# Copying the transposed exponentials of two heads: one instruction on ScalarE, or one on ScalarE and one on VectorE

## The chip, the cores and the metric

The kernel runs on one core of a Trainium2 chip. Time is the device time of one execution in microseconds. The kernel before ran three times, with a median of 3295.2 us (3294.69 to 3299.05), and once more under the profiler.

## The reference

Four blocks act in turn on 16 sequences of 256 tokens and 128 features, all in fp32. Each has the form `x = x + layernorm(block(layernorm(x)))`:

- a Nystrom attention with 16 heads and 128 landmarks (`_L0_attn_ref`);
- two layers of a local attention (8 heads of 64, windows of 64 tokens with the window before, q and k normalised and rotated) and a gated feed-forward part of 341 hidden features (`_L0_ffn_ref`);
- a causal attention with 16 heads of 8 features and a bias that falls with the distance (`_L1_attn_ref`);
- a mixture of 8 experts of rank 64 of which the best two are used (`_L1_ffn_ref`).

What matters here are the two attentions in the middle. In both, a head's scores become `softmax(scores + mask)`, which is then multiplied by the values:

```python
sim = jnp.where(mask, -jnp.finfo(sim.dtype).max, sim)      # local
attn = jax.nn.softmax(sim, axis=-1)
out = jnp.einsum('bhwij,bhwjd->bhwid', attn, bv)
...
score = jnp.where(causal[None, None, :, :], score, -jnp.inf)   # causal
attn = jax.nn.softmax(score, axis=-1)
out = jnp.einsum('bhqk,bkhd->bqhd', attn, v).reshape(B, S, D)
```

## The kernel before, in words

The program has two parts with a barrier between them. The first does the Nystrom attention for all sequences. The second takes the other blocks, sequence by sequence, in four lanes: lane n works on the sequences n, n + 4, n + 8, n + 12, and has two of the eight banks of PSUM to itself (`both(lane)` is the pair; `b0` and `b1` are its first and second bank). One sequence goes through local attention and feed-forward twice, then the causal attention, then the experts.

For each lane and engine there is a generator (`pe_local`, `act_local`, `dve_local`, `pe_causal` and so on). A `yield` ends a step. `interleave` (line 74) runs all lanes a step at a time, lane 0 first, each lane six steps behind the lane before it, and each engine gets its instructions in that order. So the order on every engine is fixed when the program is built: a round holds one step of each lane, and an instruction that waits holds up whatever lanes come behind it on its engine. Waits are for semaphores by name: `did("act.et0")` counts up when the instruction is done, `at("act.et0")` is what another engine waits for.

Both attentions work on pairs of heads, head 0 of the pair in the lane's first bank and head 1 in the second. One pass is:

- TensorE computes the scores of both heads, for 2 x 128 queries against 128 and 192 or 256 keys (L859, L1221);
- VectorE adds mask or bias, writes the sums to SBUF and keeps the row maxima (`dve_peaks`, L793), and negates the maxima (L1009, L1296);
- ScalarE takes the exponentials, two instructions a head (L951, L1265);
- TensorE transposes them, three squares of 128x128 a head, into the head's bank, 384 columns (L868, L1230), and signals each head on its own (`pe.turned0`, `pe.turned1`);
- the transposed exponentials are copied to SBUF (the tile `et`, or `exp_t[:, c]`), head 0 by ScalarE (L956, L1270) and head 1 by VectorE (L1013, L1300);
- TensorE multiplies them with the values (L877 and L879, L1238). In the causal attention this is done after two passes, c = 0 and 1, and at c = 1 TensorE waits for the copies of c = 0 before it writes the next scores (L1221) into the same banks;
- VectorE divides by the row sums (L1017 and L1019; in the causal attention L1305 and L1310, after ScalarE's copy L1273 and another transpose, L1244).

The local attention has 4 passes in a layer, 2 layers and 16 sequences: 128 passes. The causal one has 8 in each of 16 sequences: 128. In a pass of the local attention the steps are scores and peaks; exponentials; transposes and copies; product and division, so four rounds. In the causal attention they are three rounds a pass and two more after each second one, so eight rounds for two passes. While all four lanes are in the causal attention each round therefore holds one lane's peaks, one lane's exponentials and one lane's copies.

Of the kernel before, what the change touches and what calls it, by code (L numbers as in the profile page):

```python
# [10 lines left out]
ACT = mybir.ActivationFunctionType  # L11
# [18 lines left out]
KEYS = 3 * P  # L30
# [61 lines left out]
def bass_four_blocks(nc, io):  # L92
    n_seq = io["x"].shape[0]
    n_tiles = n_seq * TPS
    pe, act, dve, pool, sp = nc.tensor, nc.scalar, nc.vector, nc.gpsimd, nc.sync
    top = ExitStack()
    with top:
# [4 lines left out]
        psum = top.enter_context(nc.psum_tensor("psum", [P, 2 * LANES, BANK], F32))  # L102
# [9 lines left out]
        def both(lane):  # L112
            return psum[:, 2 * lane:2 * lane + 2, :]
# [694 lines left out]
        def pe_local(lane, layer, here):  # L808
            did, at = seq.of(lane)
            hT = feats[lane]  # L810
            x_q, x_k, t2, squares, ex, et, o_rows, o_turn = b_views(lane)
            b0 = psum[:, 2 * lane, :]
            pe_turn(lane, here)
            yield
            pe.wait_ge(*b_load[layer].all())
            pe.wait_ge(*at("act.feat"))

            def projected(kind, name):
                for i in range(TPS):
                    if kind:  # L820
                        pe.wait_ge(*at(f"act.{'qk'[kind - 1]}{i}"))
                    pe.matmul(psum[:, 2 * lane + i, :], hT[:, i * P:(i + 1) * P], wqkv[layer][:, kind * INNER:(kind + 1) * INNER],  # L822
                              start=True, stop=True).then_inc(*did(f"pe.{name}{i}"))

            def turned(rows, name):
                for i in range(TPS):
                    pe.wait_ge(*at(f"pool.roped_{name}{i}"))
                    for c in range(4):
                        mm = pe.transpose(psum[:, 2 * lane + i, c * P:(c + 1) * P], rows[:, i, c * P:(c + 1) * P], ident[:, :])
                    mm.then_inc(*did(f"pe.{name}_turned{i}"))  # L830

            projected(0, "q")
            yield
            projected(1, "k")
            yield
            yield
            projected(2, "v")
            yield
            yield
            pe.wait_ge(*at("act.v"))  # L840
            pe.wait_ge(*at("dve.v"))
            turned(x_q, "q")
            yield
            yield
            pe.wait_ge(*at("act.q_turned"))
            pe.wait_ge(*at("dve.q_turned"))
            turned(x_k, "k")
            yield
            pe.wait_ge(*at("act.k_turned"))
            pe.wait_ge(*at("dve.k_turned"))  # L850
            pe.wait_ge(*at("pool.gap"))
            for c in range(HEADS_B // 2):

                if c:
                    pe.wait_ge(*at("dve.o"))
                for i, (lo, hi) in enumerate(SPANS_B):
                    for h in range(2):
                        rows = slice(64 * h, 64 * h + 64)
                        mm = pe.matmul(psum[:, 2 * lane + h, lo:hi], q_turn[lane][rows, c, i * P:(i + 1) * P],  # L859
                                       k_turn[lane][rows, c, i * (P - WIN):i * (P - WIN) + hi - lo], start=True, stop=True)  # L860
                        if i:
                            mm.then_inc(*did(f"pe.scored{h}"))
                yield
                yield
                for h in range(2):
                    pe.wait_ge(*at(f"act.exped{h}"))
                    for n in range(3):
                        mm = pe.transpose(psum[:, 2 * lane + h, n * P:(n + 1) * P], ex[:, h, n * P:(n + 1) * P], ident[:, :])  # L868
                    mm.then_inc(*did(f"pe.turned{h}"))
                yield  # L870

                pe.wait_ge(*at("act.et0"))
                pe.wait_ge(*at("dve.et1"))
                for h in range(2):
                    for i in range(TPS):
                        out = b0[:, 65 * (2 * h + i):65 * (2 * h + i) + 65]
                        mm = pe.matmul(out, et[:, h, i * P:(i + 1) * P], values[lane][:, 0, 2 * c + h, :], start=True, stop=(i == 0))  # L877
                        if i:
                            mm = pe.matmul(out, et[:, h, 2 * P:KEYS], values[lane][:, 1, 2 * c + h, :], start=False, stop=True)  # L879
                mm.then_inc(*did("pe.o"))  # L880
                yield
            pe.wait_ge(*at("dve.o"))
            for i in range(TPS):
                for c in range(4):
                    mm = pe.transpose(psum[:, 2 * lane + i, c * P:(c + 1) * P], o_rows[:, i, c * P:(c + 1) * P], ident[:, :])  # L885
                mm.then_inc(*did(f"pe.turned{i}"))
            yield
            pe.wait_ge(*at("act.o_turn"))
            pe.wait_ge(*at("dve.o_turn"))
            for i in range(TPS):  # L890
                for c in range(4):
                    mm = pe.matmul(b0[:, i * P:(i + 1) * P], o_turn[:, c, i * P:(i + 1) * P], wo[layer][:, c, :],  # L892
                                   start=(c == 0), stop=(c == 3))
            mm.then_inc(*did("pe.wo"))
            yield

        def act_local(lane, layer):
# [47 lines left out]
            for c in range(HEADS_B // 2):  # L945
                yield
                for h in range(2):
                    eights = sm[:, 48:64].rearrange("p (i h) -> p h i", i=TPS)[:, 2 * c + h, :]
                    act.wait_ge(*at("dve.negated"))
                    for i, (lo, hi) in enumerate(SPANS_B):  # L950
                        mark = act.activation(ex[:, h, lo:hi], ex[:, h, lo:hi], ACT.Exp, bias=sm[:, 4 + 2 * h + i:5 + 2 * h + i],  # L951
                                              scale=eights[:, i:i + 1])
                    mark.then_inc(*did(f"act.exped{h}"))
                yield
                act.wait_ge(*at("pe.turned0"))
                act.activation(et[:, 0, :], psum[:, 2 * lane, 0:KEYS], ACT.Copy).then_inc(*did("act.et0"))  # L956
                yield
                yield
            act.wait_ge(*at("pe.turned0"))
# [4 lines left out]
        def dve_local(lane, layer, here):  # L964
# [37 lines left out]
            for c in range(HEADS_B // 2):  # L1002
                for h in range(2):
                    dve.wait_ge(*at(f"pe.scored{h}"))
                    dve_peaks(lane, h, SPANS_B, band, ex[:, h, :], sm)
                minus = sm[:, 112:128].rearrange("p (i h) -> p h i", i=TPS)[:, 2 * c:2 * c + 2, :]
                pair = lambda lo: sm[:, lo:lo + 4].rearrange("p (h i) -> p h i", h=2)
                dve.wait_ge(*at("dve.peak1"))
                dve.tensor_tensor(pair(4), pair(0), minus, ALU.mult).then_inc(*did("dve.negated"))  # L1009
                yield  # L1010
                yield
                dve.wait_ge(*at("pe.turned1"))
                dve.tensor_copy(et[:, 1, :], b1[:, 0:KEYS]).then_inc(*did("dve.et1"))  # L1013
                yield
                dve.wait_ge(*at("pe.o"))
                o = b0[:, 0:260].rearrange("p (h i e) -> p h i e", h=2, i=2)
                dve.reciprocal(pair(8), o[:, :, :, HD_B]).then_inc(*did("dve.inv"))  # L1017
                dve.wait_ge(*at("dve.inv"))
                dve.tensor_tensor(o_rows[:, :, c * P:(c + 1) * P].rearrange("p i (h d) -> p h i d", h=2), o[:, :, :, 0:HD_B],  # L1019
                                  bc(pair(8), HD_B), ALU.mult).then_inc(*did("dve.o"))  # L1020
                yield
# [169 lines left out]
        def pe_causal(lane, here):  # L1191
# [18 lines left out]
            for g in range(QUADS):  # L1210
                for c in range(2):

                    if c:
                        pe.wait_ge(*at("act.et0"))
                        pe.wait_ge(*at("dve.et1"))
                    elif g:
                        pe.wait_ge(*at("dve.written"))
                    for i, (lo, hi) in enumerate(SPANS_C):
# [12 lines left out]
                        mm.then_inc(*did(f"pe.turned{h}"))  # L1231
                    yield

                pe.wait_ge(*at("act.et0"))
                pe.wait_ge(*at("dve.et1"))
                for i in range(TPS):
                    for j in range(4):
                        mm = pe.matmul(b0[32 * j:32 * j + 9, i * P:SEQ], c_values[lane][:, i, head_of(g, j), :],  # L1238
# [9 lines left out]
        def act_causal(lane):  # L1248
# [10 lines left out]
            for g in range(QUADS):  # L1259
                for c in range(2):  # L1260
# [5 lines left out]
                                                  scale=1.0)  # L1266
                        mark.then_inc(*did(f"act.exped{h}"))
                    yield
                    act.wait_ge(*at("pe.turned0"))
                    act.activation(exp_t[:, c, 0, :], b0[:, 0:KEYS], ACT.Copy).then_inc(*did("act.et0"))  # L1270
                    yield
                act.wait_ge(*at("pe.pv"))
                act.activation(rows, b0[:, 0:SEQ], ACT.Copy).then_inc(*did("act.rows"))  # L1273
# [3 lines left out]
        def dve_causal(lane, here):  # L1277
# [12 lines left out]
            for g in range(QUADS):  # L1290
                for c in range(2):
# [4 lines left out]
                    dve.tensor_scalar(sm[:, 4:8], sm[:, 0:4], -1.0, None, ALU.mult).then_inc(*did("dve.negated"))  # L1296
                    yield
                    yield
                    dve.wait_ge(*at("pe.turned1"))
                    dve.tensor_copy(exp_t[:, c, 1, :], b1[:, 0:KEYS]).then_inc(*did("dve.et1"))  # L1300
                    yield
                yield
                dve.wait_ge(*at("pe.rows"))
# [299 lines left out]
```

## Time and profile before

| | us |
|---|---|
| median of 3 runs | 3295.2 (3294.69 to 3299.05) |
| profiled execution | 3292.4 |
| its span, first to last instruction | 3291.1 |
| TensorE matmuls busy | 2789.5 (85%) |
| VectorE busy | 2132.8 (65%) |
| ScalarE busy | 1855.4 (56%) |
| GpSimd busy | 1265.5 (38%) |
| mean granted clock of TensorE | 0.933 of full speed |

Busy times are unions over the whole span of the profiled execution. Matmuls overlap each other, so a busy TensorE is not one that works at its peak. DMA is 1.2% of the engines' time and matters little. The second part begins at about 1600 us.

### The profile page before, as it was taken

How to read it: one execution, taken by the hardware profiler on the slowest of the kernel's cores; microseconds unless marked ns; L12 is line 12 of the kernel's file. 1: busy time of each engine (PE TensorE's matmuls, PEld its weight loads, DVE VectorE, ACT ScalarE, POOL GpSimd, SP SyncE). 2: the span in 40 equal slices, each digit the busy share in tenths (PEclk: the TensorE clock that was granted, in tenths of full speed). 3: DMA queues.
4: the chain of work that ended last, by engine and by line, in shares of the span. 5: the costliest groups of instructions: out<-in, count | busy, mean ns of one | idle time of the engine just before them, and what ended most of it. 6: DMA issues, size and time to landing. Idle time of an engine off the chain costs nothing.

```text
span 3291.1 us, 58740 instructions
## 1 busy us (share of the span) xinstructions
PE 2789.5 (85%) x21827; PEld 2204.7 (67%) x21827; DVE 2132.8 (65%) x6799; ACT 1855.4 (56%) x4759; POOL 1265.5 (38%) x1320
## 2 busy tenths in 40 slices
PE   4769999999999999996689876888768998589976
PEld 2348888888888888885367653667546675367754
DVE  4336666666666666664577676676776766766675
ACT  4644554454445544553467665676646766567664
POOL 2434443444334433442746105471044810357200
PEclk9999999999999999998789887998878999799996
DMA  1000000000000000001000000000000000000000
GB/s 30 1 1 1 1 1 1 1 1 1 1 1 1 1 1 1 1 1 61 13 1 1 1 3 10 3 1 1 1 10 4 1 1 1 10 4 1 1 1 7
DMA packets 18909, 15.83 MB, mean 5 GB/s; under 512 B 2880, under 2 KB 17344, under 8 KB 18624
## 3 DMA queue, kind: packets, MB, share of 16 engines
q1 hardware_dynamic: 18624, 12.07, 1.2%
q8 instruction: 173, 2.83, 0.4%
q14 instruction: 112, 0.92, 0.1%
HBM read 9.97 MB, written 2.10 MB: 4 GB/s over the span
## 4 chain that ended last, share of the span: by engine, by line
PE 29%; DVE 14%; ACT 5%; DMA 2%; POOL 1%; issue 1%; SPq 0%; DVEq 0%; POOLq 0%
PE psum L822 5%; DVE work L793 4%; PE psum L1221 3%; PE psum L1110 3%; PE psum L877 2%; PE psum L859 2%; PE psum L892 2%; PE psum L868 2%; PE psum L1230 2%; PE psum L1238 2%; ACT work L951 1%; PE psum L879 1%; DVE small L974 1%; PE psum L885 1%; DVE stream L734 1%
## 5 line engine op out<-in xcount | busy, mean ns | idle before, releaser
L626 POOL TENSOR_TENSOR a_turn<-a_turn,a_raw 128x544 f32<-128x544 f32 (+1 forms) x384 | 442.2, 1162 | 803.8 <-DVE a_raw L559 803.8
L410 PE MATMUL psum<-a_state 128*128 128x136 f32 x3072 | 412.3, 286 | 0.5 <-DVE a_state L565 0.5
L415 PE MATMUL psum<-a_raw 128*128 128x136 f32 x3072 | 405.8, 283 | 6.0 <-DVE a_raw L559 6.0
L415 PEld LDWEIGHTS psum<-a_raw 128*128 128x128 f32 x3072 | 373.7, 190 | 39.9 <-issue 28.1
L410 PEld LDWEIGHTS psum<-a_state 128*128 128x128 f32 x3072 | 379.8, 193 | 29.5 <-issue 28.5
L498 ACT ACTIVATE a_turn<-a_state 128x544 f32<-128x544 f32 (+1 forms) x320 | 181.4, 578 | 352.1 <-DVE a_state L565 350.5
L559 DVE SCALAR_TENSOR_TENSOR a_raw<-a_state,psum 128x544 f32<-128x544 f32 x384 | 275.2, 720 | 111.0 <-PE psum L410 106.6
L565 DVE SCALAR_TENSOR_TENSOR a_state<-psum,a_turn 128x544 f32<-128x544 f32 x320 | 230.0, 722 | 116.6 <-PE psum L415 67.3
L822 PE MATMUL psum<-b_wqkv,feat 128*128 128x512 f32 x384 | 218.6, 699 | 56.3 <-ACT work L908 50.3
L951 ACT ACTIVATE work<-work,small 128x128 f32<-128x128 f32 (+1 forms) x512 | 223.1, 510 | 36.5 <-DVE small L1009 35.7
L764 POOL TENSOR_TENSOR x<-x,stream 128x256 f32<-128x256 f32 x64 | 46.8, 732 | 484.9 <-DVE stream L734 484.9
L793 DVE CUSTOM_DVE_ANT_0 work<-psum,c_bias 128x128 f32<-128x128 f32 (+1 forms) x512 | 152.4, 354 | 93.5 <-PE psum L1221 92.9
L877 PE MATMUL psum<-values,work 128*128 128x65 f32 x1024 | 161.9, 283 | 56.4 <-DVE work L1013 31.8
L1265 ACT ACTIVATE work<-work,small 128x128 f32<-128x128 f32 (+1 forms) x512 | 188.1, 443 | 15.5 <-DVE small L1296 15.2
L877 PEld LDWEIGHTS psum<-values,work 128*128 128x128 f32 x1024 | 143.6, 201 | 76.6 <-issue 44.6
L1053 POOL TENSOR_TENSOR work<-work,b_rope 128x512 f32<-128x512 f32 x128 | 160.0, 1271 | 43.0 <-ACT k_turn L913 43.0
L506 ACT ACTIVATE a_raw<-psum,a_small 128x128 f32<-128x128 f32 x512 | 139.6, 391 | 57.4 <-DVE a_small L582 57.4
L477 ACT ACTIVATE a_raw<-psum,a_small 128x256 f32<-128x256 f32 x256 | 100.5, 475 | 112.0 <-DVE a_small L540 112.0
L822 PEld LDWEIGHTS psum<-b_wqkv,feat 128*128 128x128 f32 x384 | 75.9, 219 | 128.0 <-issue 66.6
L1058 POOL TENSOR_TENSOR work<-work 128x512 f32<-128x512 f32 x128 | 159.9, 1271 | 0.0
L793 DVE CUSTOM_DVE_ANT_0 work<-psum,b_band 128x128 f32<-128x128 f32 (+1 forms) x512 | 134.5, 318 | 37.8 <-PE psum L859 37.4
L1221 PE MATMUL psum<-k_turn,work 32*128 32x128 f32 (+1 forms) x1024 | 124.7, 365 | 37.8 <-ACT work L1270 21.2
(241 smaller groups left out, 6353.2 us busy)
## 6 DMA issues: line engine op xcount, KB each, us to landing
stream<-in_x SPq DMA_DIRECT2D x4, 512.0 KB, 6.4
x<-in_x SPq DMA_DIRECT2D x16, 128.0 KB, 2.1
out<-x SPq DMA_DIRECT2D x16, 128.0 KB, 1.8
b_wqkv<-in_b_wqkv SPq DMA_DIRECT2D x2, 768.0 KB, 5.0
f_w<-in_f_w SPq DMA_DIRECT2D x2, 341.0 KB, 5.7
b_rope<-in_b_rope SPq DMA_DIRECT2D x2, 256.0 KB, 4.3
b_wo<-in_b_wo SPq DMA_DIRECT2D x2, 256.0 KB, 5.6
d_w<-in_d_w SPq DMA_DIRECT2D x2, 256.0 KB, 3.3
```

Of the source, the lines that this page charges most:

```text
L410: mm = pe.matmul(out_of(j), st[:, j, 0:P], st[:, j, :], start=True, stop=True)
L415: mm = pe.matmul(out_of(j), diff[:, j, 0:P], diff[:, j, :], start=True, stop=True)
L498: act.activation(part[:, :, columns], st[:, :, columns], ACT.Copy, scale=3.375 * SIGMA / 2.75).then_inc(*did("act.part"))
L559: dve.scalar_tensor_tensor(out=pairs_of(diff), in0=pairs_of(st[:, :, :]), scalar=-3.5 * s, in1=two[:, :, 0:2 * MW], op0=ALU.mult, op1=ALU. ...
L565: dve.scalar_tensor_tensor(out=pairs_of(st[:, :, :]), in0=two[:, :, 0:2 * MW], scalar=-1.0 / (2.75 * s ** 2), in1=pairs_of(lin), op0=ALU.m ...
L626: pool.tensor_tensor(lin[:, :, columns], part[:, :, columns], diff[:, :, columns], ALU.subtract).then_inc(*did("pool.lin"))
L793: mark = dve.tensor_tensor_reduce(out=ex[:, lo:hi], in0=psum[:, 2 * lane + h, lo:hi], in1=bias[:, lo:hi], scale=1.0, scalar=LOWEST, op0=AL ...
L822: pe.matmul(psum[:, 2 * lane + i, :], hT[:, i * P:(i + 1) * P], wqkv[layer][:, kind * INNER:(kind + 1) * INNER], start=True, stop=True).th ...
L877: mm = pe.matmul(out, et[:, h, i * P:(i + 1) * P], values[lane][:, 0, 2 * c + h, :], start=True, stop=(i == 0))
L951: mark = act.activation(ex[:, h, lo:hi], ex[:, h, lo:hi], ACT.Exp, bias=sm[:, 4 + 2 * h + i:5 + 2 * h + i], scale=eights[:, i:i + 1])
L1221: mm = pe.matmul(psum[:, 2 * lane + h, lo:hi], q_t[part_of, i * P:(i + 1) * P], k_turn[lane][part_of, 2 * (g // 2) + c, 0:hi - lo], start= ...
L1265: mark = act.activation(ex[:, h, lo:hi], ex[:, h, lo:hi], ACT.Exp, bias=sm[:, 4 + 2 * h + i:5 + 2 * h + i], scale=1.0)
```

## The change

One ScalarE instruction reads 384 columns in each of the lane's two banks and writes both heads' part of the SBUF tile, where before ScalarE copied head 0 and VectorE head 1. It waits for the second head's transposes (`pe.turned1`), ScalarE's copy before waited for the first head's. TensorE then waits for one semaphore, `act.et`, in the place of two. VectorE's steps lose the copy and the wait ahead of it; all steps stay in their rounds. The same is done in the local and in the causal attention:

```diff
@@ pe_local
-                pe.wait_ge(*at("act.et0"))
-                pe.wait_ge(*at("dve.et1"))
+                pe.wait_ge(*at("act.et"))
@@ act_local
-                act.wait_ge(*at("pe.turned0"))
-                act.activation(et[:, 0, :], psum[:, 2 * lane, 0:KEYS], ACT.Copy).then_inc(*did("act.et0"))
+                act.wait_ge(*at("pe.turned1"))
+                act.activation(et, both(lane)[:, :, 0:KEYS], ACT.Copy).then_inc(*did("act.et"))
@@ dve_local
-                dve.wait_ge(*at("pe.turned1"))
-                dve.tensor_copy(et[:, 1, :], b1[:, 0:KEYS]).then_inc(*did("dve.et1"))
@@ pe_causal, in both places that wait
-                pe.wait_ge(*at("act.et0"))
-                pe.wait_ge(*at("dve.et1"))
+                pe.wait_ge(*at("act.et"))
@@ act_causal
-                    act.wait_ge(*at("pe.turned0"))
-                    act.activation(exp_t[:, c, 0, :], b0[:, 0:KEYS], ACT.Copy).then_inc(*did("act.et0"))
+                    act.wait_ge(*at("pe.turned1"))
+                    act.activation(exp_t[:, c, :, :], both(lane)[:, :, 0:KEYS], ACT.Copy).then_inc(*did("act.et"))
@@ dve_causal
-                    dve.wait_ge(*at("pe.turned1"))
-                    dve.tensor_copy(exp_t[:, c, 1, :], b1[:, 0:KEYS]).then_inc(*did("dve.et1"))
```

## Rows read from the trace of the kernel before

**Rows 1.** The page's first line, whole span
```profile
span 3291.1 us, 58740 instructions
```

**Rows 2.** The page's part 4: shares of the span in the last-ending chain
```profile
PE 29%; DVE 14%; ACT 5%; DMA 2%; POOL 1%; issue 1%; SPq 0%; DVEq 0%; POOLq 0%
```

**Rows 3.** Busy time by stretches: length, engines' busy us, clock, DMA share, GB/s
```profile
1600.00:3291.00 1691.00, 1379.52 (x9625) 1025.51 (x9624) 1170.39 (x4822) 1085.20 (x2577) 645.08 (x694) 0.89 0.01 3
2100.00:2200.00 100.00, 93.48 (x647) 72.22 (x645) 68.93 (x241) 76.55 (x168) 62.37 (x69) 1.00 0.00 1
...
2300.00:2400.00 100.00, 77.67 (x675) 52.64 (x676) 71.37 (x389) 62.66 (x171) 4.91 (x6) 0.88 0.01 4
```

**Rows 4.** Groups by line and shape, whole span: busy us, mean ns | idle before
```profile
L1013 DVE COPY work<-psum 128x384 f32<-128x384 f32 x128 | 70.3, 550 | 23.3 <-PE psum L868 22.6
L1300 DVE COPY work<-psum 128x384 f32<-128x384 f32 x128 | 69.8, 550 | 11.4 <-PE psum L1230 10.2
...
L1270 ACT ACTIVATE work<-psum 128x384 f32<-128x384 f32 x128 | 61.9, 485 | 65.8 <-PE psum L1230 65.3
...
L1380 ACT ACTIVATE work<-psum 128x1024 f32<-128x1024 f32 x16 | 16.4, 1024 | 0.2
```

**Rows 5.** Waits, 1600 to 3291 us: waited for, total us, times, longest us
```profile
PE psum L1238 <- DVE work L1300: 34.4, 36, 1.7
PE psum L877 <- DVE work L1013: 31.8, 20, 8.6
PE psum L877 <- ACT work L956: 23.9, 16, 5.4
PE psum L1221 <- ACT work L1270: 21.2, 12, 3.0
PE psum L1221 <- DVE work L1300: 16.6, 21, 1.0
PE psum L1238 <- ACT work L1270: 10.8, 4, 3.3
```

**Rows 6.** Timeline, causal attention: start us, length us, instruction [idle before]
```profile
2321.18 0.88 PE L1230 MATMUL psum<-ident,work 128*128 128x128 f32 x6
...
2321.76 0.49 ACT L1270 ACTIVATE work<-psum 128x384 f32<-128x384 f32 x1 [1.58 <-PE psum L1230]
...
2322.15 2.86 ACT L1265 ACTIVATE work<-work,small 128x128 f32<-128x128 f32 x8
...
2323.24 0.55 DVE L1300 COPY work<-psum 128x384 f32<-128x384 f32 x1
...
2323.93 0.84 PE L1238 MATMUL psum<-work,c_values 128*9 128x256 f32 x16 [1.67 <-DVE work L1300]
...
2324.91 0.37 ACT L1273 ACTIVATE work<-psum 128x256 f32<-128x256 f32 x1
...
2331.91 0.49 ACT L1270 ACTIVATE work<-psum 128x384 f32<-128x384 f32 x1 [0.92 <-PE psum L1230]
...
2332.74 0.55 DVE L1300 COPY work<-psum 128x384 f32<-128x384 f32 x1
```

**Rows 7.** Chain of waits in time order: start us, share of it us, work
```profile
2207.17 0.47 DVE work L1013
2207.64 0.60 DVE values L990
...
2323.33 0.47 DVE work L1300
...
2323.93 0.84 PE psum L1238 x16
```

**Rows 8.** Chain of waits, local attention: a ScalarE copy on it
```profile
2109.26 0.39 ACT work L956
```

**Rows 9.** Timeline of TensorE, causal attention: first and last of five bursts
```profile
2342.00 0.84 PE L1238 MATMUL psum<-work,c_values 128*9 128x256 f32 x16 [0.37 <-DVE work L1300]
...
2362.78 0.84 PE L1238 MATMUL psum<-work,c_values 128*9 128x256 f32 x16 [0.82 <-DVE work L1300]
```

More of the change, by code:

```diff
@@ L1232, in pe_causal @@
                     yield
-                pe.wait_ge(*at("act.et0"))
-                pe.wait_ge(*at("dve.et1"))
+                pe.wait_ge(*at("act.et"))
                 for i in range(TPS):
```

## The prediction

> **What bounds the kernel now.** I read the page first: its span, and in its part 4 the chain that ended last [rows 1, 2]. The reader is to see there that the chain names TensorE with 29%, VectorE with 14% and ScalarE with 5% of the span, and little else: it reaches back only to the stage behind the barrier, some 1691 us long. The first stage (the landmark attention, with its own lines) is not touched. Next comes the table by stretches [rows 3]. Over 1600 to 3291 us TensorE is busy 1380 us, VectorE 1170, ScalarE 1085. In a stretch of local attention (2100 to 2200) TensorE is busy 93 of 100 us; in one of causal attention (2300 to 2400) it is 78, with VectorE at 71 and ScalarE at 63. So in the local loop mostly TensorE sets the pace, and in the causal loop no engine is full: the order of the four lanes on each engine does it, every engine taking its lanes' steps in a fixed order.
>
> Third, the waits [rows 5]. Before its second product with the copied exponentials, or the next scores, TensorE was released last by VectorE's copy in 20 + 36 + 21 = 77 cases (31.8 + 34.4 + 16.6 = 83 us of idle time) and by ScalarE's copy in 16 + 12 + 4 = 32 cases (23.9 + 21.2 + 10.8 = 56 us). VectorE's half is the late one more than twice as often. Fourth, the chain of waits in order of time, over the whole stage: I went through it for the pieces of the two VectorE copies. There are 95: in 36 (27 of the local loop, 9 of the causal) VectorE goes on with other work behind the copy, in 59 (10 and 49) TensorE is what follows; one of each kind, with its successor, stands in [rows 7].
>
> **What the change removes.** 128 + 128 copies of 128x384 on VectorE (L1013 and L1300), 550 ns each [rows 4]: 141 us of its 1170. Each holds its successor up by 0.47 us (a copy at 2207.17, the next piece at 2207.64 [rows 7]).
>
> **What it adds.** 256 copies on ScalarE (L1270, and L956 with its like) become 768 wide instead of 384. The trace has no 768-wide copy; it is bounded from below by the 384-wide one, 485 ns, and from above by the activation of 128x1024 over the same pair of banks, 1024 ns [rows 4]. Between these two the slope is 539/640 = 0.84 ns an element, so 485 + 384 x 0.84 = 808 ns, 0.32 us more each, 83 us of ScalarE in all. I take 0.81 us. The even line between the rows speaks for that, and the 1024-wide one already crosses the border between banks.
>
> **What it moves.** ScalarE's wait changes from the first head's transposes to the second's. In [rows 6] the six transposes run from 2321.18 for 0.88 us and ScalarE's copy begins 0.58 us after their start, so the second head is there 0.30 us later. Behind the waiting copy in ScalarE's queue stand the exponentials of the next lane (2322.15 in the same rows), and for those wait the next transposes of that lane on TensorE. No DMA is moved, and neither SP's nor POOL's queue is passed.
>
> **Four terms.**
> A. The 36 copies behind which VectorE goes on: 36 x 0.47 = 17 us come off the chain. What stands behind them had been released already, so I count them in full: -17 us.
> B. The 59 copies that release TensorE. Here not the copy's length counts but how much earlier both halves are there. In [rows 6] the transposes end at 2322.06; one copy of 0.81 us would end at 2322.87, while VectorE, busy with another lane's peaks until 2323.24, ended at 2323.79 and TensorE began at 2323.93: 0.9 us gained. Most are milder. In the second case of the same rows ScalarE's copy begins at 2331.91, so the second head is there at 2332.21 and one copy would end at 2333.02; VectorE's, begun at 2332.74, ended at 2333.29: 0.27 us gained. With that as the typical value, 59 x 0.27 = 16 us. Next late then are ScalarE's own queue and TensorE's turn, which take about half back: -8 us.
> C. The cases in which ScalarE's copy already was last. There are 32 among TensorE's waits, of which 23 are on the chain (one of them in [rows 8]). Each gets 0.32 us longer, and some start 0.30 us later; with 0.4 us each, 23 x 0.4 = +9 us.
> D. ScalarE's longer queue in all other places: 83 us of work in a stage with 1691 - 1085 = 606 us of ScalarE's idle time. Its cover is that idle time, and it fails where the chain runs through ScalarE, which is 5% of 3291 = 165 us of the 1691, a tenth: 83 x 0.1 = +8 us. If the cover were gone everywhere it would be the whole 83.
> The sum is -17 - 8 + 9 + 8 = -8 us against the profiled execution's own 3292.4 us (its span of 3291.1 and 1.3 around it), so 3284. The median of the runs, 3295.2, lies 2.8 us above the profiled one: 3287 us.
>
> A rule speaks against this change. The Trainium skill, TensorEngine Tiling (Array Packing), section PSUM Bottleneck, says to use ScalarE and VectorE both to empty PSUM. The trace agrees for a pair that finds both engines free: two halves side by side take 550 ns [rows 4], one instruction by its estimate 810. By the rule alone the kernel would lose 0.26 us in each of 256 places, at most 67 us. The trace disagrees where it matters, since VectorE mostly isn't free [rows 5, 6]. Its case is the first rival below.
>
> **The rivals.**
> 1. ScalarE becomes the bound in the causal loop: slower. Eight rounds of the four lanes took 20.8 us (the bursts of L1238 at 2342.00 and 2362.78, four intervals [rows 9]). ScalarE's work in them is now eight pairs of exponentials of 1.43 us (2.86 for two), eight copies of 0.49 and four of 0.37 [rows 6]: 16.8 us. With 0.81 for the copies it is 19.4 of 20.8. That is 93%, and there are two places a cycle where a lane's copy follows on its own exponentials with only TensorE's transposes between, so ScalarE must stand still. For it: 1.4 us of slack is little for two stalls. Against it: instructions overlap (an exponential starts 0.39 us after the start of a copy of 0.49 in [rows 6]), so that 0.1 us of each is not real. If it holds, each of the 128 causal copies costs its 0.32 us, 41 us; the local loop then keeps its halves of C and D, 4 + 4, and its part of A and B, 27 x 0.47 = 13 and 10 x 0.27 / 2 = 1: 41 + 8 - 14 = +35, 3330, and with every second causal copy hit +15, 3310. It decides as soon as the cycle passes 20.8.
> 2. No change: 3290 to 3301. In the local loop TensorE is 93% busy, so what VectorE gives back is idle time; in the causal loop the freed 0.47 us turns into a wait for ScalarE. For it: the terms are of the same size with both signs (25 off, 17 on), and half a microsecond saved in one round is easily eaten by an in-order queue in the next. Against it: VectorE holds 14% of the span on the chain [rows 2], more than ScalarE by nearly three.
> 3. The relief is larger: all 95 pieces on the chain, 28.1 us of L1300 and 18.0 of L1013 summed over them, go, with C paid: -46 + 9 = -37, 3258. For it: VectorE's copies stand on the chain far more often than ScalarE's. Against it: B's half that goes back.
> That the change does not do what it says is hardly possible: the loads of both engines move by the instructions' count.
>
> **How the numbers follow.** Forecast (some 5 to 20 us faster, 3275 to 3290) 0.33; rival 2 (3290 to 3301) 0.29; rival 1 (3302 to 3330) 0.28; rival 3 0.10. What a measurement can tell from no change is 0.2%, 6.6 us here. Faster by more than that (below 3288.6): the forecast less 0.02 at its upper edge, and rival 3, 0.41; within: 0.29 + 0.02 = 0.31; slower: 0.28. The likeliest single case gives 3287. The range leaves out rival 3's far half (0.05) and what of rival 1 has more than every second copy hit (0.13): 3264 to 3313, 0.82 inside; the forecast's own range is the one above.
>
> **What would show each step.** The 768-wide copies at 790 to 830 ns each, and VectorE's busy time down by 141 us, show the prices. A: L990 and the peaks of L793 no longer stand behind a copy in the chain. B and C: TensorE's waits for VectorE ahead of L877, L1221 and L1238 vanish, and those for ScalarE rise from 56 us to less than 56 + 83 if the forecast holds, to more if rival 1 does. D: ScalarE's part of the chain grows from 5% by about half a point; if it grows to 8% or more, rival 1 is at work. Bursts of L1238 further apart than 20.8 us over eight undisturbed rounds show the same. If the chain's VectorE share falls and TensorE's idle time does not, it is rival 2. The forecast is wrong if the time is above 3290, or if it falls while the waits for ScalarE have grown by more than those for VectorE have shrunk.

## The result and the profile after

The changed kernel took 3255.8 us in the median of four runs (3253.5 to 3257.3), the kernel before 3296.0 beside it: a ratio of 0.9874, with a 95% interval of 0.9859 to 0.9890, 40 us faster. The forecast said 3287, with a range from 3264: right in direction, too small in size by a factor of five. The number of rival 3, 3258, is the one that came out.

The first lines of the page of the kernel after (span; busy time and share by engine; engines' shares of the span in the chain that ended last):

```profile
span 3256.0 us, 58228 instructions
...
PE 2777.9 (85%) x21827; PEld 2187.6 (67%) x21827; DVE 2026.8 (62%) x6543; ACT 1927.9 (59%) x4759; POOL 1265.0 (39%) x1320
...
PE 28%; DVE 10%; ACT 9%; DMA 2%; POOL 1%; issue 1%; SPq 0%; DVEq 0%; POOLq 0%
```

They answer [rows 1, 2]: the span fell by 35.1 us, VectorE on the chain from 14% to 10%, while ScalarE rose from 5% to 9%. The groups of the two new copies in the kernel after (busy us, mean ns | idle before):

```profile
L1265 ACT ACTIVATE work<-psum 128x768 f32<-128x768 f32 x128 | 101.7, 805 | 55.5 <-PE psum L1226 55.0
L955 ACT ACTIVATE work<-psum 128x768 f32<-128x768 f32 x128 | 101.4, 804 | 51.5 <-PE psum L868 50.6
```

They answer [rows 4]: 805 ns, as priced (808). Busy time of the changed part in the kernel after (columns as in [rows 3]):

```profile
1600.00:3256.00 1656.00, 1368.69 (x9637) 1008.72 (x9635) 1064.92 (x4572) 1160.98 (x2581) 648.54 (x698) 0.90 0.01 3
```

Against [rows 3] VectorE lost 105 us and ScalarE gained 76. The prediction had 141 and 83, counts times durations; the records of neighbouring instructions overlap, so that each copy of 550 ns took only 0.41 us out of VectorE's busy time (105 / 256). TensorE was busy 1379.5 of 1691 us before and 1368.7 of 1656 now: its idle time fell from 311.5 to 287.3, 24 us, and its busy time by 11 (by the pages 11.6 over the whole span, for the same 21827 matmuls). So about a third of the gain is TensorE's own work taking less time, a point taken up below. Waits from 1600 us on, in the kernel after (total us, times, longest us):

```profile
DVE work L793 <- PE psum L1217: 119.3, 113, 3.0
DVE work L793 <- PE psum L859: 69.5, 76, 3.5
...
PE psum L876 <- ACT work L955: 39.7, 35, 5.7
PE psum L1217 <- ACT work L1265: 31.8, 36, 3.2
PE psum L1233 <- ACT work L1265: 30.5, 29, 3.7
```

The last three answer [rows 5]: the 83 us that TensorE waited for VectorE's copies are gone, those for ScalarE rose from 56 to 102, in all 37 us less. The first two turn the tables: VectorE now stands 189 us ahead of its peaks (L793) and waits for TensorE's scores; before it was 93 + 37 us:

```profile
L793 DVE CUSTOM_DVE_ANT_0 work<-psum,c_bias 128x128 f32<-128x128 f32 x256 | 73.8, 288 | 93.5 <-PE psum L1221 92.9
...
L793 DVE CUSTOM_DVE_ANT_0 work<-psum,b_band 128x128 f32<-128x128 f32 x256 | 72.8, 285 | 37.8 <-PE psum L859 37.4
```

(Both are groups of the kernel before.) VectorE is early now where it used to be late.

**The causal loop, before and after.** Here are two successive cycles of eight rounds (four intervals of the bursts of [rows 9]) on one set of four sequences, first in the kernel before:

```profile
2318.90:2342.00 23.10, 20.06 (x184) 13.97 (x185) 15.92 (x90) 15.82 (x44) 0.00 (x0) 0.85 0.01 2
2342.00:2362.80 20.80, 15.70 (x173) 10.67 (x176) 16.02 (x90) 14.26 (x41) 0.73 (x1) 1.00 0.00 1
```

and in the kernel after:

```profile
2302.40:2322.60 20.20, 18.00 (x186) 11.54 (x188) 12.55 (x84) 18.04 (x45) 0.00 (x0) 1.00 0.00 1
2322.60:2342.00 19.40, 16.43 (x170) 10.39 (x170) 12.44 (x82) 17.00 (x42) 0.72 (x1) 1.00 0.01 2
```

In the second cycle ScalarE goes from 14.3 of 20.8 us to 17.0 of 19.4, VectorE from 16.0 to 12.4, and both cycles are shorter. Over all four sets these eight full cycles, two for each, took 176.1 us before and 158.5 after: 17.6 us, half of the 35.1 us by which the span fell. The chain of waits shows who closed the ring, that is the engines that wait for one another in turn and so set the length of a cycle (start us, share of it us, work). Kernel before:

```profile
2342.84 0.90 PE psum L1221 x8
2343.74 0.27 DVE work L793
...
2345.13 0.19 DVE work L793
...
2346.43 0.47 DVE work L1300
2346.90 0.14 issue
2347.03 0.84 PE psum L1238 x16
2347.87 0.91 PE psum L1221 x8
2348.78 0.27 DVE work L793
```

Scores (L1221), in this round two lanes' peaks one behind the other, then another lane's copy (L1300), then the product and the next scores, over and over. The copy is a short piece of the ring, but here it stands in VectorE's queue behind 2.7 us of other lanes' peaks. Kernel after, the same place in the loop:

```profile
2322.59 0.84 PE psum L1233 x16
2323.43 1.51 PE psum L1217 x16
2324.93 0.82 PE psum L1226 x6
2325.76 0.02 issue
2325.78 0.81 ACT work L1265
2326.59 2.76 ACT work L1260 x8
2329.34 0.27 ACT work L1268
2329.61 0.70 ACT work L1265
2330.31 0.04 issue
2330.36 0.92 PE psum L1217 x8
```

Now the ring runs from TensorE through ScalarE's copy and exponentials (L1260); VectorE has no piece in these rows.

### The profile page after: what moved, and what is told of

It reads as the page before. It is cut to its first block, busy times and chain, and to the rows that moved or that the text cites. A ratio compares the mean times of both kernels' runs of the same rounds, so it can differ in the third digit from the quotient of the medians.

```text
span 3256.0 us, 58228 instructions
## 1 busy us (share of the span) xinstructions
PE 2777.9 (85%) x21827; PEld 2187.6 (67%) x21827; DVE 2026.8 (62%) x6543; ACT 1927.9 (59%) x4759; POOL 1265.0 (39%) x1320
## 4 chain that ended last, share of the span: by engine, by line
PE 28%; DVE 10%; ACT 9%; DMA 2%; POOL 1%; issue 1%; SPq 0%; DVEq 0%; POOLq 0%
PE psum L822 5%; PE psum L1107 3%; PE psum L1217 3%; PE psum L876 2%; ACT work L1260 2%; PE psum L859 2%; PE psum L1226 2%; DVE work L793 2%; ACT work L1265 2%; PE psum L891 2%; PE psum L868 1%; ACT work L950 1%; PE psum L1233 1%; DVE small L973 1%; PE psum L878 1%; PE psum L884 1%
## 5 line engine op out<-in xcount | busy, mean ns | idle before, releaser
L822 PE MATMUL psum<-b_wqkv,feat 128*128 128x512 f32 x384 | 211.1, 677 | 57.1 <-ACT work L907 50.6
L950 ACT ACTIVATE work<-work,small 128x128 f32<-128x128 f32 (+1 forms) x512 | 222.1, 510 | 19.5 <-DVE small L1008 19.2
L793 DVE CUSTOM_DVE_ANT_0 work<-psum,c_bias 128x128 f32<-128x128 f32 (+1 forms) x512 | 152.4, 354 | 119.3 <-PE psum L1217 119.3
L1260 ACT ACTIVATE work<-work,small 128x128 f32<-128x128 f32 (+1 forms) x512 | 188.0, 443 | 13.9 <-DVE small L1291 13.8
L793 DVE CUSTOM_DVE_ANT_0 work<-psum,b_band 128x128 f32<-128x128 f32 (+1 forms) x512 | 134.5, 318 | 70.3 <-PE psum L859 69.5
```

The source lines that it names most:

```text
L793: mark = dve.tensor_tensor_reduce(out=ex[:, lo:hi], in0=psum[:, 2 * lane + h, lo:hi], in1=bias[:, lo:hi], scale=1.0, scalar=LOWEST, op0=AL ...
```

## The experiments

Each ratio is to the kernel before, timed beside it on the same chip, with its 95% interval; the difference in us is that of the two medians.

**The two parts of the change alone.** `causal_only` has the three edits of the causal functions, `local_only` those of the local ones.

> The change in the causal attention alone; the local attention is as before. Queue theory (the copy stood in VectorE's queue behind another lane's peaks, and what came behind it there was held up): from the first lane's milestones in the two traces the causal part is about 5 us shorter in each of four batches, so 18 to 26 us faster, 3270 to 3278. Single-instruction theory (one instruction and one wait in the place of two): half of the 40 us, as half of the passes are here, 3273 to 3279, so this run does not part the two. By the forecast on record the causal loop gains next to nothing, as ScalarE fills up there: 3288 to 3300.

> The change in the local attention alone. Queue theory: the rest of the 40 us, 14 to 22 us faster, 3274 to 3282, if the two parts add up. Forecast on record: 27 copies off VectorE's queue give 13 us, half of the ScalarE terms takes 8 back, 3288 to 3293. If this and the causal run add up to far more or less than 40 us, the parts work on each other through the hand-over between the loops.

Measured: 0.9927 (0.9901 to 0.9953), -25 us, and 0.9951 (0.9930 to 0.9971), -17 us. They add up to 42, the whole is 40: two separate gains, by the medians the larger in the causal loop, where my terms came to about nothing.

**One instruction or two.** In `two_act` VectorE copies nothing, and ScalarE does both heads, each behind its own transposes:

```
-act.wait_ge(*at("pe.turned1"))
-act.activation(et, both(lane)[:, :, 0:KEYS], ACT.Copy).then_inc(*did("act.et"))
+for h in range(2):
+    act.wait_ge(*at(f"pe.turned{h}"))
+    mark = act.activation(et[:, h, :], psum[:, 2 * lane + h, 0:KEYS], ACT.Copy)
+mark.then_inc(*did("act.et"))
```

> Nothing on VectorE, but ScalarE copies the two heads with two instructions of 128x384, each behind its own head's transposes. 0.97 us of ScalarE a pass instead of 0.81, 41 us more in all, but only 0.49 us of it behind the second head. Queue theory: the gain stays, 3250 to 3268. Single-instruction theory: it is gone, 3285 to 3300. ScalarE as the bound of the causal loop: 128 x 0.16 = 20 us slower than the changed kernel, 3270 to 3280.

Measured: 0.9882 (0.9857 to 0.9907), -40 us, and timed again 0.9852 (0.9836 to 0.9869), -51. So the wide instruction isn't what gains. The Trainium skill, Perfetto Trace Analysis, section Optimizing Scalar/DVE Operations, advises breaking instructions up where an engine that isn't full makes others stand. The trace agrees in the loop (cycles of 19.6 and 18.7 us instead of 20.2 and 19.4), but the total can't be told from the changed kernel's 0.9874.

**What was it that VectorE gave up: the wait, or the time?** All three kernels are the changed one; `wait_left` adds to VectorE's queue the old wait alone, `dummy_wait` the wait and an addition of 128x384 that nobody reads, `dummy_nowait` that addition alone:

```
+dve.wait_ge(*at("pe.turned1"))                        # wait_left, dummy_wait
+dve.tensor_tensor(idle_out[lane][:, :], band[:, :], band[:, :], ALU.add)   # dummy_wait, dummy_nowait
```

> The changed kernel with VectorE's old wait for the second head's transposes left in its place, but no work behind it. The run with wait and dummy work lost 30 of the 40 us. If the wait is what costs (VectorE stands still for TensorE's transposes with other lanes' peaks queued behind): 3275 to 3285 here. If the occupied time costs: 3255 to 3262.

> The changed kernel, with a VectorE instruction of about the old copy's length (an addition of the band to itself, 128x384, into scratch) in the old copy's place and behind the old wait for the second head's transposes. Nobody waits for it. Queue theory, part one (what stands behind the copy on VectorE): most of the gain goes, 3280 to 3300. Queue theory, part two (TensorE's wait for a copy that is late behind peaks): the gain stays but for what the occupation costs, 3256 to 3272. Single-instruction theory: 3256 to 3262.

> The changed kernel with the dummy work on VectorE in the old copy's place, without the wait. Occupation theory: nearly all of the 30 us lost with the wait is lost here too, 3275 to 3290. Wait theory: 3256 to 3265. The two together with the run that leaves the wait alone should add up to the 30 us.

Measured: 0.9901 (0.9871 to 0.9931), -30 us; 0.9972 (0.9958 to 0.9987), -10; 0.9995 (0.9973 to 1.0018), -2. The wait costs little: 10 us, within the two intervals. Work that no instruction waits for takes back 38 of the 40 us in `dummy_nowait`, 30 in `dummy_wait`. Three things stand against reading this as the whole answer: the additions occupy more than the copies did (VectorE's busy time in `dummy_nowait` is 2154.5 us, 128 more than in the kernel after, where the copies' going took 105); they lengthen GpSimd's busy time from 1265.0 to 1286.7 us; and they do not cost where the change gained. The same two cycles in `dummy_nowait`:

```profile
2317.60:2338.10 20.50, 17.98 (x184) 11.59 (x184) 16.61 (x94) 18.24 (x45) 0.00 (x0) 1.00 0.00 1
2338.10:2358.00 19.90, 16.39 (x170) 10.42 (x170) 15.06 (x86) 17.31 (x42) 0.73 (x1) 1.00 0.01 2
```

VectorE is as busy in the two together as in the kernel before (31.7 us; before 31.9), and yet they last 20.5 and 19.9 us and not 23.1 and 20.8. The eight full cycles take 158.8 us in `wait_left`, 162.2 in `dummy_wait` and 161.7 in `dummy_nowait`: of the 17.6 us gained there, neither the wait nor the work takes back more than 4. The loss lies outside these cycles. So in the full causal loop the gain is neither VectorE's wait nor its time; what is left there is the copy itself, which TensorE no longer gets from VectorE's queue, and the clock that came with it.

The next four runs use dummies that read nothing, or run on ScalarE.

**The price of a microsecond on each engine.** Four kernels: `dve_dummy` and `act_dummy` are the kernel before with a dummy behind each of VectorE's and of ScalarE's 256 copies, `dummy_memset` and `act_dummy_after` the kernel after with the same two dummies.

```
+dve.memset(idle_out[lane][:, :], 0.0)                          # dve_dummy, dummy_memset
+act.activation(idle_out[lane][:, 0:P], band[:, 0:P], ACT.Copy) # act_dummy, act_dummy_after
```

> The kernel before, with a memset of 128x384 (378 ns) on VectorE behind each of its 256 copies of the lower head's transposes... that is 128 in the local and 128 in the causal part on the two queues' one copy each, 256 in all, 97 us of work that nobody waits for. It is the mirror of the ScalarE dummy, whose 77 us cost nothing. Theory, the prediction's terms were mis-sized because VectorE's occupied time was the price: its share of the chain of the second part was 442 of 1691 us, 26%, so +20 to +30 us. Rival, only the copies' place in front of TensorE counted (the dummy stands behind them): within 5 us of the kernel before.

> The kernel before, with a copy of 128x128 from SBUF to SBUF on ScalarE behind each of its 256 copies of the upper head's transposes (work that nobody waits for; some 0.25 to 0.3 us each, so 65 to 77 us of ScalarE's time, near the 83 us that the change gave it). Theory, time of an engine costs its share of the chain: ScalarE's share before was 165 of 1691 us, 10%, so +6 to +8 us, up to +14 if its share rises on the way to the 18% that it has after the change. Rival a, ScalarE's time costs what VectorE's was worth (some 24 to 28%): +16 to +21 us. Rival b, ScalarE has free time in the causal loop (16.8 of 20.8 us per eight rounds, 19.0 with the dummies) and none of it counts: 0, within 4 us.

> The kernel after, with a memset of 128x384 on VectorE where its copy stood, without a wait (work that nobody waits for, and that reads nothing). The dummies of the earlier runs read two operands and cost 29 to 34 us for 150 to 164 us of VectorE's time, about 20 to 24%. Theory, VectorE's occupied time is what counts: 20 to 24% of 256 times this memset's duration, so +10 to +12 us at 0.2 us each, +20 to +25 at 0.4, +27 to +33 at 0.55. Rival, the dummy's reads got in the way of GpSimd or of others and that was the cost: within 5 us of the kernel after (3256, that is 0.988 of the kernel before), whatever the memset takes.

> The kernel after, with the copy of 128x128 from SBUF to SBUF on ScalarE (301 ns, 77 us in all) behind each of its 256 copies of both heads. In the kernel before the same dummy cost nothing. Theory, after the change ScalarE's queue is what the causal loop waits for (cycles of 20.2 and 19.4 us, 19.4 us of ScalarE's work in each): the dummies add 8 x 0.3 = 2.4 us to each of some 12 cycles, +25 to +30 us in the causal part and a few in the local one, so +20 to +35 over the kernel after (0.987 to 0.998 of before's ratio scale). Rival, ScalarE's time still has room: within 5 us of the kernel after.

The dummies, by tile, in `dve_dummy`:

```profile
L1015 DVE MEMSET idle_out<- x128: 378/378/378, 1611.4 to 3148.7; 128x384 f32 x128
L1303 DVE MEMSET idle_out<- x128: 378/378/378, 1857.2 to 3299.8; 128x384 f32 x128
```

and in `act_dummy` (minimum, median and maximum ns):

```profile
L958 ACT ACTIVATE idle_out<-b_band x128: 295/301/312, 1606.0 to 3106.3; 128x128 f32<-128x128 f32 x128
L1273 ACT ACTIVATE idle_out<-b_band x128: 296/301/318, 1847.3 to 3249.7; 128x128 f32<-128x128 f32 x128
```

By the pages' first part they add 80 us to VectorE's busy time and 47 to ScalarE's in the kernel before, 69 and 48 in the kernel after. The price is the difference in time divided by that. The chain share is the engine's share of the chain in the host kernel's page (14, 5, 10 and 9% of the span) divided by the changed part's share of the span. The last column is what the eight full causal cycles of the profiled execution grew by:

| dummy on | host | ratio (interval) | us against the host | price of a busy us | chain share | eight cycles, us |
|---|---|---|---|---|---|---|
| VectorE | before | 1.0111 (1.0086 to 1.0136) | +36 | 0.45 | 0.27 | +0.8 |
| ScalarE | before | 0.9997 (0.9984 to 1.0009) | -2 | 0 | 0.10 | 0.0 |
| VectorE | after | 0.9915 (0.9896 to 0.9934) | +14 | 0.20 | 0.20 | +1.6 |
| ScalarE | after | 0.9923 (0.9908 to 0.9937) | +14 | 0.30 | 0.18 | +8.4 |

(For the two hosted by the kernel after, its own -40 us is taken off, so each carries the scatter of two measurements, some 8 us.) Before, VectorE's time was dear and ScalarE's free; after, both cost something, and which more these intervals don't tell. With VectorE's price after, giving it back the 105 us would cost 21 of the 40; whether the rest is the copies' better place (term B) or a price that grows with the queue, the totals don't settle. For the full causal loop the cycles do. `dve_dummy`, two cycles as above:

```profile
2341.20:2364.30 23.10, 20.08 (x184) 13.64 (x185) 18.49 (x98) 15.74 (x44) 0.00 (x0) 0.85 0.01 2
2364.30:2385.50 21.20, 15.68 (x170) 10.64 (x170) 18.25 (x98) 14.28 (x41) 0.73 (x1) 0.99 0.00 1
```

2.6 and 2.2 us more of VectorE than in the kernel before, and the cycles are 0.0 and 0.4 us longer. The dummy stands behind the copy, where VectorE next waits for scores; there its time is nearly free, while the copy itself is a piece of the ring. So in these cycles the place is what counts, and VectorE's price is paid elsewhere: where not all four lanes are in the causal attention, and in the other blocks. Much of it is not waiting at all: `dve_dummy`'s profiled execution, the longest of its four and 49 us longer than that of the kernel before, has TensorE busy 39 us longer for the same 21827 matmuls (2828.7 against 2789.5; 5 of the 39 in the first part of the program, which has no dummy), at a mean granted clock of 0.87 instead of 0.89 in the second part. Its idle time grew by 10.

For ScalarE the same cycles show where it is free and where not. `act_dummy`:

```profile
2315.20:2338.30 23.10, 20.06 (x188) 13.75 (x192) 16.00 (x91) 17.22 (x53) 0.00 (x0) 0.85 0.01 2
2338.30:2359.00 20.70, 15.83 (x170) 10.56 (x171) 15.95 (x89) 15.80 (x49) 0.73 (x1) 1.00 0.01 1
```

1.4 and 1.5 us more of ScalarE than in the kernel before, and the cycles have not moved. `act_dummy_after`:

```profile
2311.50:2332.40 20.90, 18.36 (x188) 11.58 (x191) 12.64 (x84) 19.64 (x53) 0.00 (x0) 1.00 0.00 1
2332.40:2352.60 20.20, 16.72 (x170) 10.37 (x170) 12.60 (x82) 18.56 (x51) 0.73 (x1) 1.00 0.01 2
```

Here 1.6 us more of ScalarE make the cycles 0.7 and 0.8 us longer. I had expected 2.4 us, eight durations, with no slack left; ScalarE's stalls still took some of it. In the first and the last set the second cycle took 21.5 us, at a granted clock of 0.85.

**The other engine, and the order.** `all_dve` gives both heads to one VectorE copy of 768 columns. `copies_first` is the kernel before, with VectorE's queue in each round turned so that lanes that copy go ahead of lanes that take peaks.

> The mirror image: one VectorE instruction copies both heads over both banks, ScalarE none, TensorE waits for one semaphore. Single-instruction theory: about as fast as the changed kernel, 3250 to 3275. Queue theory: VectorE, the engine with the late copies, gets 384 x 1.04 ns = 0.4 us more in each of 256 passes, 102 us, of which a quarter lies on the chain as VectorE does before, and the copy comes later for TensorE: 3320 to 3380. By TensorE's clock alone, with more pauses: slower too, so it does not part queue and clock.

> The kernel before, both engines copying, but in each round VectorE gets the lanes that copy ahead of the lanes that compute peaks (VectorE's order alone changes). Late-copy theory (TensorE's 77 waits for copies that stand behind another lane's peaks are what the change removed): most of the gain comes without moving any work, 3262 to 3280. Occupation theory (VectorE's 550 ns a pass): no gain or little, 3285 to 3300, as VectorE's work is the same. Against the gain: a copy put first makes the peaks behind it wait for TensorE's transposes.

Measured: 1.0178 (1.0153 to 1.0203), +59 us, and 1.0621 (1.0593 to 1.0649), +205. Groups of `all_dve`:

```profile
L1010 DVE COPY work<-psum 128x768 f32<-128x768 f32 x128 | 121.5, 949 | 24.3 <-PE psum L868 24.1
L1293 DVE COPY work<-psum 128x768 f32<-128x768 f32 x128 | 121.4, 952 | 13.7 <-PE psum L1226 12.2
```

So one VectorE copy is 145 ns longer than ScalarE's. Both heads on VectorE cost 59 us, both on ScalarE gain 40. In `copies_first` the copies stand in the queue for transposes that aren't there yet (waits of VectorE), with the other lanes' steps, peaks among them, behind them:

```profile
DVE work L1310 <- PE psum L1240: 181.9, 102, 4.8
DVE work L1023 <- PE psum L878: 158.5, 98, 3.3
```

So this order does not get the copies earlier; no other order was tried.

**On from here.** With ScalarE now in the ring, `rows_dve` gives the causal part's copies of the value rows back to VectorE, and `rows_two` does so in `two_act`; both two-instruction kernels were then timed once more, side by side.

```
-act.wait_ge(*at("pe.pv"))
-act.activation(rows, b0[:, 0:SEQ], ACT.Copy).then_inc(*did("act.rows"))
+dve.wait_ge(*at("pe.pv"))
+dve.tensor_copy(rows, b0[:, 0:SEQ]).then_inc(*did("dve.rows"))
```

> The kernel after, with the causal part's copies of the value rows (64 of 128x256, 369 ns each on ScalarE) on VectorE instead. Theory, ScalarE is what the causal loop now waits for (19.4 us of work per eight rounds of two lanes, and a cycle of 19.4 us): its ledger falls by 2 x 0.55 us to about 18.3, 16 cycles or so make up to -17 us, and VectorE's 64 x 0.42 = 27 us cost 23% or +6, so -11, 3243 to 3250. Rival a, the two engines balance already and a copy costs on VectorE what it frees on ScalarE: within 4 us of the kernel after. Rival b, VectorE's copy stands in its queue ahead of the other lane's peaks, as the removed copies did: +5 to +15 us.

> The same move of the value rows to VectorE, but with the two heads copied by two ScalarE instructions, each behind its own transposes (its loop had 19.6 and 18.7 us cycles against 20.2 and 19.4). Theory, ScalarE's time bounds the causal loop: this one has two fixed costs of about 0.19 us more per pair, but starts half of the copy earlier; 3240 to 3250, within 5 us of the kernel with one instruction. Rival, with ScalarE relieved the start of the copy decides and no longer its length: 5 to 10 us faster than with one instruction.

> The kernel with two ScalarE copies, each behind its own head's transposes, once more beside the next one on one chip: 0.988 of the kernel before, as it had.

> The same with the value rows copied by VectorE, once more: 0.985 if moving 64 copies of 128x256 (369 ns each) from ScalarE to VectorE is worth the 8 to 11 us that the causal stretches of the traces show; the same ratio as the one without the move if that was scatter.

Measured: 0.9871 (0.9843 to 0.9898) and 0.9849 (0.9830 to 0.9868); again, `two_act` 0.9852 and `rows_two` 0.9869 (0.9847 to 0.9891). The cycles did get shorter (19.7 and 19.2 us in `rows_dve`, 19.2 and 18.6 in `rows_two`), but over the eight of them that is 2.8 us against the kernel after and 1.9 against `two_act`, less than the totals can tell. None of these is shown to beat the changed kernel.

## Why the prediction missed

**What held.** The prices of the instructions. The sign, and C's and B's signs in the waits: VectorE's 83 us vanished, ScalarE's stayed below 139. That VectorE is the engine to relieve, by the chain's 14% against 5%. Not so its busy time, 141 us less by the forecast and 105 measured, nor ScalarE's half a point on the chain, which became four.

**The step that failed is the size of A and B, VectorE's side of the sum.** I took only the 95 pieces of its copies that stood on the one recorded chain, priced 36 of them in full (A, -17) and 59 at 0.27 us with half given back (B, -8): -25 us, against +17 on ScalarE's side.

*B, the copy's place, was too small in the causal loop.* By my terms the causal pieces gave 11 us there (9 x 0.47 and 49 x 0.27 / 2), most of which ScalarE's side took back. `causal_only` measured -25, and the eight full cycles alone got 17.6 us shorter with ScalarE's longer copies already paid. The wait and the work that VectorE gave up, put back, took at most 4 of these 17.6. What is left is that TensorE no longer waits for a copy behind other lanes' peaks (its waits for copies in the causal attention fell from 83 to 62 us net) and, for a part, TensorE's clock.

*A, the relief of VectorE's queue, was counted on the recorded pieces alone.* Outside these cycles work that is no piece of the ring costs time too, as the dummies show: where peaks and copies share one queue, what stands behind starts later whether or not the longer piece is on the record. By `dve_dummy`'s price the whole of what VectorE gave up would be worth 105 x 0.45 = -47 us (-37 to -59 by its interval). ScalarE's side is 0 at its price before and 76 x 0.30 = +23 at its price after, so the balance by these prices is -24 to -47, and -40 came. That the sum fits is partly luck: only 0.8 us of `dve_dummy`'s cost lies in the eight cycles, where the change gained half of its sum, and most of that cost is TensorE's longer busy time, which was a third of the change's gain. How the half of the gain outside the cycles divides between queue and clock stays open.

Term D's own rule, time moved x the engine's share of the chain, would have given VectorE's side 105 x 0.27 = -28, or -38 with the 141 us that I counted: nearer, but it spreads the cost evenly too, which the cycles do not bear out. Rival 3 had nearly the right number by a sum of pieces on the recorded chain; by the above that too was luck.

**"Half given back" in B** had no row behind it. TensorE's waits for copies fell by 37 us net and its idle time by 24, so a third came back as other waits.

**The local loop** was set down as TensorE's own pace; by my terms it gave 6 us, and it gave 17 (`local_only`, 10 to 23 by its interval). TensorE busy 93 of 100 us in one stretch was no sign that nothing could be gained.

**Rival 1 was right in its mechanism and wrong in its price.** ScalarE did come to stand in the causal ring: the second cycle is 19.4 us, my ledger's figure, though the rows show 17.0 us of ScalarE's work in it, the rest being stalls and issue. What failed is its "each of the 128 copies costs its 0.32 us": that holds only past the old period, and 20.8 was never reached. Its sign, 8% or more of the chain for ScalarE, came up (9%) in a faster kernel, so it was no sign of a loss.

**The rule on PSUM.** Two engines side by side stay shorter for one pair (550 against 805 ns), and yet the kernel that uses both is the slower one by 40 us. The Trainium skill, TensorEngine Tiling (Array Packing), section PSUM Bottleneck, advises using both to empty PSUM; the runs disagree for ScalarE alone (-40 us) and agree for VectorE alone (+59 us).

**TensorE's clock, which the sum did not have.** The granted clock stood at 1.00, its level of 2.4 GHz, in all eight cycles after. Before it was 1.00 in the second cycle shown and 0.85 in the first, that is for part of it at 1.2 GHz. The cycle at 1.00 in both kernels shows what the order alone gives: 20.8 us before, 19.4 after. How long the first cycle would be at 1.00 the kernel before does not show; an estimate is 20.8, as its second, to 21.4, as the first cycle took, dummies and all, in the one set of `dve_dummy` where it had 1.00. By that the eight cycles would have been 166 to 169 us, so that 7 to 10 of the 17.6 us came with the clock and 8 to 10 from the order of the work. The clock of the first cycle, in the set shown, was 0.85 again with `local_only` and `act_dummy`, 1.00 with `causal_only`, so it goes with the causal change in these runs. What makes it fall was not tried, and how the whole gain divides stays open beyond TensorE's 11 us of shorter work.

## What to carry to other kernels

When work moves between two in-order engines, two things count: what a microsecond of each engine costs in each stage of the program, and whether the moved instruction itself closes the ring there. Counting the pieces on one recorded chain priced neither. The engine's share of that chain told here which engine was dear and which nearly free, but was up to 0.18 too low for the dear one.

An instruction that nobody waits for, added to each engine's queue, measures a price before anything is moved. But it measures it where it stands: VectorE's dummy cost 36 us in all and next to nothing in the cycles where taking VectorE's copy away gained half of its sum. So compare its trace stage by stage with that of the kernel before, and look at the busy time of the engine that should not have changed, before multiplying its price by anything.

## What the runs showed of the hardware

Copies of 768 columns over two banks took 805 ns on ScalarE and 950 on VectorE; one of 384 took 485 and 550. An addition of two SBUF operands on VectorE that nobody waited for took 550 ns in the median but up to 1.95 us, while a memset of the same shape took 378 ns each time:

```profile
L1296 DVE TENSOR_TENSOR idle_out<-b_band x128: 524/550/1950, 1850.8 to 3246.5; 128x384 f32<-128x384 f32 x128
```

(By tile, in `dummy_nowait`.) What held the addition up was not followed. And TensorE's granted clock averaged over a whole execution told nothing of the time: over 52 runs of the kernel before it lay between 0.902 and 0.935, and the 13 with 0.925 or more had a median of 3295.7 us, the 19 with 0.912 or less 3293.6.
